# A two-layer attention kernel: keys and values made inside each layer's opening instead of in a stage of their own

**Trace summary.** How to read it: one execution, slowest core, us unless ns; L and a number is a source line. 1 busy time by engine, 2 the same in 40 slices (tenths; PEclk the granted TensorE clock), 3 DMA queues, 4 the chain that set the end, 5 groups by cost and what they waited for, 6 DMA issues and landing times.

```text
span 2251.6 us, 28907 instructions
## 1 busy us (share of the span) xinstructions
PE 2137.7 (95%) x10308; PEld 1790.6 (80%) x10308; DVE 1010.5 (45%) x1678; ACT 902.2 (40%) x1341; POOL 907.1 (40%) x795
## 2 busy tenths in 40 slices
PE   4899999999999999999999999999999995799995
PEld 3688887888888888888788888888888884688884
DVE  4788887433332332332222322222222123899985
ACT  3444544423232232222444444444444443355452
POOL 1222123400000000005565575665665761378785
PEclk8899999999999999999999999999999997899997
DMA  7222241420220201203543443443443443121312
GB/s 264 63 84 80 69 134 73 169 84 1 75 75 0 75 34 40 75 0 76 159 136 110 139 154 113 144 146 106 149 130 109 153 120 129 57 62 62 120 43 75
DMA packets 112708, 218.75 MB, mean 97 GB/s; under 512 B 36456, under 2 KB 36985, under 8 KB 112380
## 3 DMA queue, kind: packets, MB, share of 16 engines
q1 hardware_dynamic: 103452, 191.03, 26.9%
q0 software_dynamic: 9184, 26.76, 3.4%
HBM read 177.88 MB, written 39.88 MB: 97 GB/s over the span
## 4 chain that ended last, share of the span: by engine, by line
PE 87%; DVE 5%; POOL 2%; DMA 2%; issue 1%; ACT 1%; SPq 0%; DVEq 0%; POOLq 0%
PE bank L119 16%; PE bank L121 16%; PE bank L120 16%; PE pair L120 11%; PE pair L119 11%; PE pair L121 11%; PE bank L843 2%; POOL order L1138 1%; PE pair L1396 1%; PE bank L788 1%; DMA x_tiles<-x 1%; DVE a_top L670 1%; DVE a_mass L677 1%; DVE a_prob L672 1%; DVE a_stats L652 0%
## 5 line engine op out<-in xcount | busy, mean ns | idle before, releaser
L1082 DVE TENSOR_TENSOR ml_h<-pair,ml_h 128x512 fp32r<-128x512 f32 (+1 forms) x272 | 183.7, 675 | 966.5 <-ACT pair L1230 964.5
L1230 ACT ACTIVATE ml_h<-pair,ml_b 128x512 fp32r<-128x512 f32 (+1 forms) x272 | 184.0, 677 | 874.5 <-PE pair L121 874.5
L119 PE MATMUL bank<-ml_w,ml_h 128*128 128x512 f32 x1056 | 415.2, 393 | 4.0 <-DVE ml_h L1082 4.0
L119 PE MATMUL pair<-xt,ml_w 128*128 128x512 f32 (+1 forms) x1088 | 417.0, 383 | 0.0
L121 PE MATMUL pair<-xt,ml_w 128*128 128x512 f32 (+1 forms) x1088 | 416.9, 383 | 0.0
L120 PE MATMUL pair<-xt,ml_w 128*128 128x512 f32 (+1 forms) x1088 | 416.9, 383 | 0.0
L121 PE MATMUL bank<-ml_w,ml_h 128*128 128x512 f32 x1056 | 412.0, 390 | 0.0
L120 PE MATMUL bank<-ml_w,ml_h 128*128 128x512 f32 x1056 | 412.0, 390 | 0.0
L1074 POOL TENSOR_TENSOR ml_w<-ml_stage,ml_w 128x1024 fp32r<-128x1024 f32 x160 | 383.8, 2399 | 0.0
L119 PEld LDWEIGHTS pair<-xt,ml_w 128*128 128x128 f32 x1088 | 204.7, 188 | 40.6
L120 PEld LDWEIGHTS pair<-xt,ml_w 128*128 128x128 f32 x1088 | 204.7, 188 | 40.4
(11 more groups left out here) (172 smaller groups left out, 3329.2 us busy)
## 6 DMA issues: line engine op xcount, KB each, us to landing
ml_stage<-w_all SPq DMA_DIRECT2D x160, 512.5 KB, 3.6
x_tiles<-x SPq DMA_DIRECT2D x24, 1024.0 KB, 5.7
a_res<-x SPq DMA_DIRECT2D x16, 1024.0 KB, 7.7
ml_other<-w_all SPq DMA_DIRECT2D x32, 256.5 KB, 5.9
ml_res<-x SPq DMA_DIRECT2D x8, 1024.0 KB, 5.6
x1s<-ml_res SPq DMA_DIRECT2D x8, 1024.0 KB, 4.3
x<-a_res SPq DMA_DIRECT2D x7, 1024.0 KB, 4.4
out<-a_res SPq DMA_DIRECT2D x7, 1024.0 KB, 4.5
```

Source lines behind the costliest of these rows:

```text
L119: pe.matmul(out, w[0], x[1], start=start, stop=False)
L1082: dve.tensor_tensor(h_hl[:, j % 2, 1, 0:n], hid_bank[j % 2][:, 0:n], h_hl[:, j % 2, 0, 0:n].bitcast(F32), ALU.subtract).then_inc(hid_ready, 1)
L1230: last = act.activation(dst, hid_bank[j % 2][:, 0:n], ACT.Relu, bias=b1[:, j:j + 1])
```

**Old kernel.**

| what | us |
|---|---|
| time, median of 3 runs | 2253.72 (2253.7 to 2254.57) |
| the profiled execution: time, span | 2253.34, 2251.6 |
| PE busy in the span | 2137.7 (95%) |
| PE busy in 0-20, 20-40, 40-60 us | 7.62, 16.48, 1.50 |
| granted clock in 40-60, 60-80, 80-100 us | 0.50, 0.83, 0.91 |
| PE busy in 1930-1950 us, granted clock there | 12.26, 0.66 |
| the three issues that fill `order` and the spare rows (L170, L172, L172) | 2.66, 1.45, 1.78 |

**Reference program.**

```python
x = x + tanh(g_xattn[0]) * attention0(layernorm(x), ctx)      # 16 heads, causal mask; q, k, v, out projections
x = x + tanh(g_ffn[0])   * routed_mlp(layernorm(x))           # shared expert + one of two experts per token
x = x + tanh(g_xattn[1]) * attention1(layernorm(x), ctx)      # 16 heads, with biases
x = x + tanh(g_ffn[1])   * layernorm-style tail of x
# both attentions: k = ctx @ Wk (+ bk), v = ctx @ Wv (+ bv)
```

**Change tried.**

`context` is gone. Each `attention` gets the context, `wk`, `wv` and their biases, and makes its own keys and values in its opening; it still stores them to device memory and loads them back by batch. In attention 0 TensorE first runs 18 products of 512 columns whose result nobody reads (on the cleared `kbd`), half of the keys' products come ahead of the first transposes, and the values come between the scores of tile 0. In attention 1 the weights and the context are loaded and split during the last tile of the MLP, and keys and values come first of all. The first tile of `x` is loaded in four parts. The split of `wo` moves from behind the softmax to before it. The fills of `order` and the spare rows move from `context` to attention 0's queue, behind the load of the values.

```diff
-    context(nc, ctx_t, wk, wv, bk, bv, k_dram, v_dram, order, [x1[TOK:LIST, :], x1s[TOK:LIST, :]])
...
+    OPENING = KEYS_4 + VALUES_2 + XT_0_4 + QT_4 + XT_4 if final else XT_0_4 + KEYS_4 + QT_4 + XT_4 + VALUES_2
...
     def sync(sp, mlp):
...
+            load_first_x()
+            load_context()
+            load_keys_weight()
+            load_weight(wq_raw, wq, w_in[0])
+            load_biases()
+            sp.dma_start(core.gate_in[:, :], core.gates.to_broadcast([P, 4])).then_inc(small_in, 16)
             sp.dma_start(x[:, 1], xv[1]).then_inc(x_loaded[1], 16)
+            load_weight(wv_raw, wv, v_in)
+            sp.wait_ge(k_ready, KC)
+            load_weight(wo_raw, wo, w_in[1])
+        store_keys(sp)
+        sp.wait_ge(kv_stored, 16)
+        sp.wait_ge(cleared, 2)
+        load_k(sp, 0)
+        sp.dma_start(res[:, 0], xv[0]).then_inc(res_loaded[0], 16)
+        sp.wait_ge(w_ready, 1)
+        sp.dma_start(res[:, 1], xv[1]).then_inc(res_loaded[1], 16)
+        store_values(sp)
+        sp.wait_ge(kv_stored, 48)
+        load_v(sp, 0)
         if final:
             sp.wait_ge(w_ready, 2)
             for r in range(3):
                 sp.dma_start(rows[:, r, :], row_dram[r:r + 1, :].to_broadcast([P, D])).then_inc(rows_in, 16)
+        else:
+            fills(sp)
...
     def tensor(pe, mlp=None):
...
         def opening():
+            if final:
+                pe.wait_ge(c_ready, 1)
+                pe.wait_ge(k_ready, KC)
+                for g in range(KC):
+                    pe.wait_ge(mlp.out_ready, mlp.ALL_OUT - 3 + g)
+                    key(g, range(KC)).then_inc(full, 1)
+                pe.wait_ge(v_ready, KC)
+                for use in VALUES_2:
+                    open_use(*use)
...
+                return
+            pe.wait_ge(cleared, 1)
+            for _ in range(18):
+                pe.matmul(bank[0][:, :], kbd[:, 0, 0, 0:P], kbd[:, 0, 0:2].rearrange("p g n -> p (g n)"),
+                          start=True, stop=True)
+            pe.wait_ge(c_ready, 1)
+            pe.wait_ge(k_ready, 2)
+            for g in range(KC):
+                key(g, (0, 1))
+            pe.wait_ge(normed_x, SUB)
+            for use in XT_0_4:
+                open_use(*use)
+            pe.wait_ge(k_ready, KC)
+            for g in range(KC):
+                key(g, (2, 3)).then_inc(full, 1)
+            pe.wait_ge(w_ready, 1)
+            pe.wait_ge(free, FIRST_DONE)
+            for use in QT_4:
+                open_use(*use)
+            pe.wait_ge(normed_x, 2 * SUB)
+            for use in XT_4:
+                open_use(*use)
+            pe.wait_ge(free, QUERY_DONE)
+            scores(0, 0, 0, False)
+            scores(0, 0, 1, False)
+            pe.wait_ge(v_ready, KC)
+            open_use(VALUE, 0)
+            scores(0, 0, 2, True)
+            open_use(VALUE, 1)
+            scores(0, 0, 3, True)
```

More of the change, by code:

```diff
@@ L33 @@
 EPS = 1e-5
+CTX = BATCH * KEYS
 KB = 1024
@@ L66, in __init__ @@
         self.gate_in, self.gate = self.small("gate_in", [P, 4]), self.small("gate", [P, 4])
-        self.made, self.gate_done = self.sem("made"), self.sem("gate_done")
+        self.blank = self.at("blank", [P, D], REST_AT + 6 * KB)
+        self.spare = self.at("spare", [LIST // HALF, HALF], REST_AT + 8 * KB, I32)
+        self.made, self.gate_done, self.blank_made, self.filled = (
+            self.sem(n) for n in ("made", "gate_done", "blank_made", "filled"))
+        self.ALL_FILLED = 48
     def at(self, name, shape, place, dt=F32):
@@ L93, in constants, with blanks, fill @@
         pool.wait_ge(self.made, 7)
[L96 to L114, removed]
+    def blanks(self, pool):
+        pool.memset(self.blank[:, :], 0.0).then_inc(self.blank_made, 1)
+        pool.iota(self.spare[:, :], pattern=[[1, HALF]], base=TOK, channel_multiplier=0).then_inc(self.blank_made, 1)
+    def fill(self, sp, order, spare_rows):
+        sp.wait_ge(self.blank_made, 2)
+        sp.dma_start(order.rearrange("(s r) o -> s (r o)", r=HALF), self.spare[:, :]).then_inc(self.filled, 16)
+        for rows in spare_rows:
+            sp.dma_start(rows.rearrange("(s p) d -> p s d", p=P),
+                         self.blank[:, :].unsqueeze(1).to_broadcast([P, HALF // P, D])).then_inc(self.filled, 16)
 def product3(pe, out, w, x, start, stop):
@@ L129, in diagonal @@
                        base=0, pattern=[[-1, P]], channel_multiplier=1).then_inc(made, 1)
[L133 to L261, removed]
-                    for k in range(KC):
-                        mm = product3(pe, bank[KC + b][:, :], [c[:, k, b * P:(b + 1) * P] for c in c_hl],
-                                      [w[:, l, 1, k, :] for w in w_hl], k == 0, k == KC - 1)
-                    mm.then_inc(full, 1)
@@ L268, in attention @@
-def attention(core, layer, x_in, x_out, wq, wo, bq, k_dram, v_dram, row_dram):
+def attention(core, layer, x_in, x_out, ctx_t, wq, wk, wv, wo, bq, bk, bv, k_dram, v_dram, row_dram, fills):
     final = row_dram is not None
@@ L287, in attention @@
     res = at(name + "res", [P, 2, SUB, D], RES_AT)
-    raw = at(name + "raw", [P, 2, KC, D], STAGE_AT)
+    raw_at = (WQ_AT, WQ_AT + 8 * KB, STAGE_AT, STAGE_AT + 8 * KB) if final else (
+        STAGE_AT, STAGE_AT + 8 * KB, RES_AT + 8 * KB, STAGE_AT)
+    wk_raw, wv_raw, wq_raw, wo_raw = (at(name + n, [P, KC, D], place)
+                                      for n, place in zip(("wk_raw", "wv_raw", "wq_raw", "wo_raw"), raw_at))
+    c_raw = at(name + "c_raw", [P, KC, CTX], PT_AT)
+    c_hl = at(name + "c_hl", [P, 2, KC, CTX], PT_AT + 4 * KB, F32R)
+    wk_hl = at(name + "wk", [P, 2, KC, D], PROB_AT, F32R)
+    wv_hl = at(name + "wv", [P, 2, KC, D], PROB_AT + 16 * KB, F32R)
+    k_all = at(name + "k_all", [P, 2, KC, CTX], HT_AT, F32R)
+    v_all = at(name + "v_all", [P, 2, 2, D], HT_AT + 8 * KB, F32R)
+    value = at(name + "value", [P, 2, D], REST_AT)
+    bias_v = at(name + "bias_v", [P, D], REST_AT + 4 * KB)
     small = core.small
-    bias_q = small(name + "bias_q", [P, KC])
+    bias_q, bias_k = small(name + "bias_q", [P, KC]), small(name + "bias_k", [P, KC])
     stats = small(name + "stats", [P, SUB, 6])
@@ L306, in attention @@
             small(name + n, [P, SUB]) for n in ("f_rstd", "f_var", "f_rstd2", "f_scale", "f_shift"))
[L307 to L314 removed]
+    c_in, c_split, c_ready, k_split, k_ready, v_in, v_split, v_ready, valued, kv_stored = (
+        sem(name + n) for n in ("c_in", "c_split", "c_ready", "k_split", "k_ready", "v_in", "v_split", "v_ready",
+                                "valued", "kv_stored"))
+    k_in = [sem(f"{name}k_in{n}") for n in range(2)]
+    x_first = [sem(f"{name}x_first{n}") for n in range(SUB)]
+    (cleared, small_in, w_hi, w_ready, k_loaded, v_loaded, stored, normed_x, norm_chain, rstd_done, norm_ready, full,
+     free, hi_done, score_full, masked, maxed, score_free, exp_done, summed, inv_done, prob_ready) = (
+        sem(name + n) for n in (
+            "cleared", "small_in", "w_hi", "w_ready", "k_loaded", "v_loaded", "stored", "normed_x", "norm_chain",
+            "rstd_done", "norm_ready", "full", "free", "hi_done", "score_full", "masked", "maxed", "score_free",
+            "exp_done", "summed", "inv_done", "prob_ready"))
+    if final:
+        rows_in, rows_done, res_biased, f_chain, f_done, f_ready, f_normed, f_scaled, out_ready = (
+            sem(name + n) for n in ("rows_in", "rows_done", "res_biased", "f_chain", "f_done", "f_ready", "f_normed",
+                                    "f_scaled", "out_ready"))
     w_in = [sem(f"{name}w_in{n}") for n in range(2)]
@@ L317, in attention @@
     res_loaded = [sem(f"{name}res_loaded{n}") for n in range(2)]
-    QT, TURN, PV, XT, OUT = "qt", "turn", "pv", "xt", "out"
+    QT, TURN, PV, XT, OUT, KEY, VALUE, XT_0 = "qt", "turn", "pv", "xt", "out", "key", "value", "xt_0"
     FULL_STEP = [(QT, 0), (QT, 1), (QT, 2), (TURN, 0), (TURN, 1), (QT, 3), (TURN, 2), (TURN, 3), (PV, 0),
@@ L324, in attention @@
     LAST_STEP = [use for use in NO_XT_STEP if use[0] != QT]
-    OPENING = [(XT, i) for i in range(4)] + [(QT, i) for i in range(4)] + [(XT, i) for i in range(4)]
+    KEYS_4, VALUES_2, XT_0_4, QT_4, XT_4 = (
+        [(kind, i) for i in range(n)] for kind, n in ((KEY, 4), (VALUE, 2), (XT_0, 4), (QT, 4), (XT, 4)))
+    OPENING = KEYS_4 + VALUES_2 + XT_0_4 + QT_4 + XT_4 if final else XT_0_4 + KEYS_4 + QT_4 + XT_4 + VALUES_2
+    BANK_0 = 2
+    KEYS_DONE, VALUES_DONE, FIRST_DONE, QUERY_DONE, SECOND_DONE = (
+        OPENING.index(use) + 1 for use in ((KEY, 3), (VALUE, 1), (XT_0, 3), (QT, 3), (XT, 3)))
+    PAIRS_4 = [score_bank[k // 2][:, k % 2 * TILE:(k % 2 + 1) * TILE] for k in range(KC)]
     N_OPEN, N_STEP = len(OPENING), len(FULL_STEP)
@@ L409, in load_v, with store_keys, store_values @@
                     "p s g c -> p (s g) c").bitcast(F32), src[:, :, j, h, :]).then_inc(v_loaded, 16)
-    def sync(sp, mlp):
+    def store_keys(sp):
+        sp.wait_ge(free, KEYS_DONE)
```

(327 more changed lines are left out.)

62 lines of the change are left out of this document (23 added, 39 removed).

**Forecast.** TensorE bounds the steps, but a serial chain of loads, normalisation, splits and softmax bounds the two openings; front 28 plus middle 11 makes 39 us less, about 2214 us. Predicted 2213 us, range 2202 to 2225.

**After the run.**

| | before | after |
|---|---|---|
| median, us | 2253.84 | 2221.57 |
| range of the runs, us | 2253.7 to 2254.57 | 2217.44 to 2223.2 |
| profiled execution: time, span, us | 2253.34, 2251.6 | 2221.09, 2219.4 |

What follows compares the result with a forecast made beforehand.

Steps and rivals of the forecast that it cites:

- Front: Attention 0's opening: removing the context block and its barrier lets its first step run freely near 73 us, about 28 us gained.
- the queries: Attention 0's opening: with the first loads shared, the queries start near 21 us and end near 34 us.
- a new wait: Attention 0's first step: about 10 us waiting for x tile 2, whose load stands behind the fills.
- the fills: Attention 0's load queue: 5.9 us of issues standing ahead of the load of x tile 2.
- the four issues of the reload: Attention 0's opening: loading the stored values back takes 5.1 us for the four load issues alone.
- the first TURN: Attention 0's first step: its first transposes would come near 62 us, with values adding about 3 us of VectorE work.
- Middle: Attention 1's first step: early split gains about 13 us, less 2 us for TensorE restarting at half clock; 11 us in the sum.
- Keys and values run there while TensorE waited for the scattered rows, so they cost little: Attention 1's opening: making keys and values fills time TensorE spent waiting; little cost, no figure given.

**Why the prediction came out as it did.**

The change brought 32.3 us (2253.84 to 2221.57 us, ratio 0.9853, interval 0.9836 to 0.987); 2213 us, some 41 us less, was forecast as the likeliest, with a range of 2202 to 2225 us. Direction and range held; the size was 8 us too large. The forecast's own sum was 39 us: 28 at the front, where 26.2 were measured, and 11 in the passage from the MLP to attention 1, where about 6 were.

**The main cause.** Attention 0's chain of load, normalisation, queries and softmax no longer waits for a block that makes all keys and values: its first load moved from 42.70 to 0.83 us, and its first step's second pair of turned probabilities from 106.54 to 80.35 us. That is 26.2 of the 32.3 us. Two runs show what it rests on. The kernel before with a context block of half the work still started attention 0 at 37.5 us, so half of the work is worth 5.2 us there. The new kernel with the keys put ahead of the opening again took 2232.57 us: 11 us lost by order alone. The rest of the 26.2 us (the other half of the block's work, the values' store and the barrier, which also left the serial front) was not separated by a run.

**Front, forecast 28 us, measured 26.2.** The mechanism was right: the queries were expected at about 21 us (measured 22.0), and a new wait because the store and reload of the values and the fills (of `order` and the spare rows) stand ahead of the load of x tile 2 (forecast: free near 73 us; measured: the tile landed at 73.8 us and the fourth query began at 75.8 us). With this load alone moved ahead, the kernel took 2214.71 us, 6.9 us less in the medians. The terms of that wait were off both ways. Too large were the fills, which took 1.5 us of the queue (64.64 to 66.12 us) and not 5.9, and the four issues of the reload, 2.6 us and not 5.1. Too early was the first TURN, which came at 66.9 us and not 62: the transposes of the second tile waited for VectorE's split of wo (2.29 us in the chain at 34.5 us), the values' store was issued at 57.95 us and took 3.6 us to land, and the reload behind it ended last. And TensorE, after idling, ran the first seven of the fourth query's twelve products at half clock (the granted clock was 0.50 in 68 to 76 us and 0.74 in 76 to 82 us). That the front's sum came within 2 us is in part luck.

**Middle, forecast 11 us, measured about 6.** The mechanism was right: the split of wo behind the softmax held up the rows' load and with it the load of x tile 2. Done alone in the old kernel, the early split gave 7.1 us (2253.29 to 2246.16 us). Its size was the step that failed: the forecast took 13 us from reading the transposes at 1944.9 us as the step's first. They were the third and fourth; the first two had already run at 1931.40 and 1937.48 us. TensorE in before:

```profile
1931.40 1.11 PE L843 MATMUL bank<-ident,a_prob 128*128 128x128 f32 x4 [4.92 <-POOL a_prob L490]
1937.48 1.12 PE L843 MATMUL bank<-ident,a_prob 128*128 128x128 f32 x4 [4.97 <-DVE a_qt L687]
1939.97 0.80 PE L119 MATMUL bank<-xt,a_wq 128*128 128x512 f32 x1 [1.37 <-DVE a_qt L687]
```

So what the late loads held was the second TURN (4.97 us, for a query's eviction that stood on VectorE behind the scaling of the rows), the fourth query and what follows. From the last softmax sum to the third and fourth TURN 7.5 us were won, and 1.7 us had been lost before it. VectorE's scaling of the three rows, which comes behind the softmax in both kernels, still delays the queries' evictions: it took 3.42 us in the new kernel and 1.28 in the old.

**What the forecast left out.** "Keys and values run there while TensorE waited for the scattered rows, so they cost little" holds for TensorE, not for the engines and transfers that prepare them. The splits of wq and wo, now right behind the MLP's last eviction on VectorE, held up GpSimd's sending of the last rows, and the first load of x came 3.3 us later behind that eviction than before (two of GpSimd's operations took 1.43 and 2.87 us instead of 0.20 and 1.00); with the splits moved back they took 0.20 and 1.00 us again. In the old kernel a like stretch sat at the normalisation, where GpSimd's first operation took 2.14 us beside the split of wq; after, it takes 0.19. And in the MLP's last tile VectorE waited 4.41 us for a gather beside the early loads of the weights, 1.96 us in before; TensorE lost 1.7 us there. That this wait comes from those loads is argued from the traces alone.

**The 18 unread products** were not priced in the forecast. Without them the kernel took 2222.73 us, within the spread of the new kernel's runs (2217.44 to 2223.2): they make the keys' products faster than the chain needs them.

**What to carry to other kernels.**

A stage that ran ahead of everything cost its whole serial chain here (42.7 us), and merging it into the next stage's opening paid more by the overlap (11 us) than half of its work was worth (5.2 us); find the first load of the chain and ask what keeps it from starting at once. When a store and reload join an in-order transfer queue, put every load that a later step needs, and whose buffer is free, ahead of the store's wait: one such load was worth about 7 us here. Before taking an event as the start of a step, count how many of its kind came before it.

**What the runs showed of the hardware.**

VectorE's split with two inputs in SBUF held GpSimd until it ended: the small operation begun at 1844.53 us ended at 1845.96, the split of wq (begun at 1843.63) at 1845.91; the indirect transfer's issue, 1.00 us elsewhere, begun at 1846.11 us ended at 1848.98, the split of wo (begun at 1845.83) at 1848.11. The Trainium skill, "SBUF — State Buffer", section "Who interferes with whom", states that a VectorE instruction with two SBUF inputs contends with a GpSimd instruction that reads SBUF, and that the one that issued first holds the port pair for the whole instruction. If the issue reads its row numbers (`ml_res_list`, in SBUF) through that pair, it would by that rule end about 1 us behind the split, an estimate from its own 1.00 us, and the trace agrees (0.87 us).

The same two engines stretch each other behind attention 1's softmax. GpSimd's last two multiplications of the probabilities took 5.81 us beside the split of wo in the old kernel, and 3.94 with the split moved away; VectorE's scaling of the rows took 3.42 us beside them in the new kernel, 3.41 in the old one with the early split alone, and 1.28 in the old one as it was, where GpSimd was idle by then.

A gather issued by GpSimd landed later when large loads stood on the other queue: from its last issue's end to VectorE's use 2.6 us in before (1852.88 to 1855.53), 5.1 us in after (1824.44 to 1829.54), and 6.1 us in the run with the splits moved (1826.31 to 1832.42). What the gather shared with those loads was not isolated by a run.

Without the unread products the keys' products started 0.21 us apart until 16.3 us and 0.12 us after that, near half and full rate of the two clock levels, while the granted clock reads 1.00 in both 0 to 10 and 10 to 20 us. At the start of this execution the spacing of the products told TensorE's rate, and that column did not.
